# Attention normalised in place in its PSUM bank, and one DMA transpose of a graph's probabilities instead of two

### What does this kernel compute?

```python
h = relu(layernorm(x)); x = x + layer0(h)      # 64 x 128 x 384, float32
h = relu(layernorm(x)); x = x + layer1(h)

# layer 0
q, k, v = heads(h @ Wq + bq), heads(h @ Wk + bk), heads(h @ Wv + bv)
scores = where(adj > 0, q @ k.T / sqrt(32) + beta * adj, -9e15)
out = softmax(scores) @ v
# layer 1
q, k, v = heads(h @ Wq.T), heads(h @ Wk.T), heads(h @ Wv.T + bv)
scores = q @ k.T / sqrt(384) + 2 * adj
out = (softmax(scores) @ v) @ Wo.T + bo        # a row whose scores are all zero gives 0
```

### What was edited?

Three things are changed.

- The normalised attention of layer 1 is written back into `ps_o`, where its sums stand, instead of into `ps_turn` (only the last eight graphs keep `ps_turn`). `attend` of the next graph then waits until the low part of the attention has been read from `ps_o`, and `turn_rows` no longer waits for it.
- The high and low parts of a graph's probabilities are turned by one DMA transpose of 128x3072, issued in the step in which the low part was issued. Before, the high part was issued one step earlier, by itself.
- In the steps of layer 1 the order within a step changes. ScalarE does `attn_high` ahead of `qk_high` and `values_high`. VectorE does `values_low`, `guard`, `normalise`, `rows_low`, `attn_low`, `qk_low`, where it did `rows_low`, `guard`, `normalise`, `values_low`, `qk_low`, `attn_low`.

```diff
--- before.py
+++ after.py
@@ -108,7 +108,6 @@
         ps_o = bank("ps_o")
         ps_turn = bank("ps_turn")
         zero_top = ps_o[:, HEADS * VW + 4:HEADS * VW + 4 + HEADS]
-        attn = ps_turn[:, 0:D]
         hidden = ps_s[:, 0:2, UNITS * P:(UNITS + 1) * P]
 
         s_w = [sem(f"s_w{n}") for n in range(RING)]
@@ -193,6 +192,12 @@
 
             return ps_qk if j == 0 else ps_o if t < BG else ps_v
 
+        def attn_of(k):
+
+            if k + LATE >= PASSES:
+                return heads(ps_turn[:, 0:D])
+            return heads(ps_o[:, 0:HEADS * VW])[:, :, 0:HD]
+
         def turned(k):
 
             return ps_s[:, k % BG, 0:D] if k < 2 * BG else ps_turn[:, 0:D]
@@ -267,18 +272,17 @@
                 sp.nop(nofuse=True)
                 sp.dma_start(rows_out[layer][at], y[:, k % RING, :]).then_inc(s_store[k % RING], DMA)
 
-            def turn_probs(k, part, first, last):
-
-                sp.wait_ge(first, k + 1)
-                sp.nop(nofuse=True)
-                sp.wait_ge(last, k + 1)
-                sp.nop(nofuse=True)
+            def turn_probs(k):
+
+                for split in (s_hi_first, s_hi_last, s_lo_first, s_lo_last):
+                    sp.wait_ge(split, k + 1)
+                    sp.nop(nofuse=True)
                 if k >= 2:
 
                     sp.wait_ge(s_o, k - 1)
                     sp.nop(nofuse=True)
-                sp.dma_start_transpose(probsT[:, k % 2, part], probs[:, k % 2, part].rearrange("p h k -> p (h k)")) \
-                    .then_inc(s_probsT[k % 2], DMA)
+                sp.dma_start_transpose(probsT[:, k % 2].rearrange("p a h q -> p (a h) q"),
+                                       probs[:, k % 2].rearrange("p a h q -> p (a h q)")).then_inc(s_probsT[k % 2], DMA)
 
             def turn_attn(k):
 
@@ -327,9 +331,7 @@
                 if layer_of(t - LATE) == 1:
                     turn_attn(t - LATE)
                 if layer_of(t - LOW) is not None:
-                    turn_probs(t - LOW, 1, s_lo_first, s_lo_last)
-                if layer_of(t - EXP) is not None:
-                    turn_probs(t - EXP, 0, s_hi_first, s_hi_last)
+                    turn_probs(t - LOW)
 
             program(step)
             for n in range(RING):
@@ -568,7 +570,7 @@
                 act.wait_ge(s_exp_last, k + 1)
                 if k >= 2:
 
-                    act.wait_ge(s_probsT[k % 2], 2 * DMA * (k // 2))
+                    act.wait_ge(s_probsT[k % 2], DMA * (k // 2))
                 nc.scalar.activation(probs[:, k % 2, 0, SHIFTED:HEADS], scores[:, k % RING, SHIFTED:HEADS, :], ACT.Copy) \
                     .then_inc(s_hi_last, 1)
 
@@ -584,7 +586,7 @@
                 if layer_of(k - 2) == 1:
 
                     act.wait_ge(s_attnT[k % 2], DMA * ((k - GRAPHS) // 2))
-                nc.scalar.activation(attn16[:, k % 2, 0, :], attn, ACT.Copy).then_inc(s_attn_hi, 1)
+                nc.scalar.activation(heads(attn16[:, k % 2, 0, :]), attn_of(k), ACT.Copy).then_inc(s_attn_hi, 1)
 
             act.wait_ge(s_consts, 4)
             nc.scalar.activation(one_exp[:, :], log_scale[:, :], ACT.Exp).then_inc(s_one_exp, 1)
@@ -628,11 +630,11 @@
                     if exps:
                         exp_first(t - EXP)
                 else:
+                    if late == 1:
+                        attn_high(t - LATE)
                     if layer_of(t) == 1:
                         qk_high(t, 0)
                         values_high(t)
-                    if late == 1:
-                        attn_high(t - LATE)
                     if layer_of(t) == 1:
                         qk_high(t, 1)
                     if exps:
@@ -770,7 +772,7 @@
                     if layer_of(k - 1) == 1:
 
                         dve.wait_ge(s_attn_lo, k - GRAPHS)
-                    nc.vector.tensor_tensor(heads(attn), sums, r, ALU.mult).then_inc(s_attn, 1)
+                    nc.vector.tensor_tensor(attn_of(k), sums, r, ALU.mult).then_inc(s_attn, 1)
                 else:
                     dve.wait_ge(s_recip, k + 1)
                     if k >= RING:
@@ -781,7 +783,7 @@
             def attn_low(k):
 
                 dve.wait_ge(s_attn_hi, k - GRAPHS + 1)
-                nc.vector.tensor_tensor(attn16[:, k % 2, 1, :], attn, attn16[:, k % 2, 0, :],
+                nc.vector.tensor_tensor(heads(attn16[:, k % 2, 1, :]), attn_of(k), heads(attn16[:, k % 2, 0, :]),
                                         ALU.subtract).then_inc(s_attn_lo, 1)
 
             def finish(k):
@@ -874,18 +876,18 @@
                 else:
                     if late is not None:
                         reciprocals(t - LATE)
-                    if layer_of(t + SPLIT) is not None:
-                        rows_low(t + SPLIT)
+                    if layer_of(t) == 1:
+                        values_low(t)
                     if late == 1:
                         guard(t - LATE)
                     if late is not None:
                         normalise(t - LATE)
-                    if layer_of(t) == 1:
-                        values_low(t)
+                    if layer_of(t + SPLIT) is not None:
+                        rows_low(t + SPLIT)
+                    if late == 1:
+                        attn_low(t - LATE)
                     if layer_of(t) == 1:
                         qk_low(t, 0)
-                    if late == 1:
-                        attn_low(t - LATE)
                     if layer_of(t + STAT) is not None:
                         statistics(t + STAT)
                     if layer_of(t) == 1:
@@ -985,14 +987,14 @@
 
             def attend(k):
 
-                pe.wait_ge(s_probsT[k % 2], 2 * DMA * (k // 2 + 1))
+                pe.wait_ge(s_probsT[k % 2], DMA * (k // 2 + 1))
                 if layer_of(k) == 1:
                     pe.wait_ge(s_v_lo, k + 1 - GRAPHS)
 
                 if layer_of(k - 1) == 0:
                     pe.wait_ge(s_y, k)
                 elif layer_of(k - 1) == 1:
-                    pe.wait_ge(s_attn, k - GRAPHS)
+                    pe.wait_ge(s_attn if k - 1 + LATE >= PASSES else s_attn_lo, k - GRAPHS)
                 for h in range(HEADS):
                     for m, (a, b) in enumerate(((0, 0), (0, 1), (1, 0))):
                         ins = nc.tensor.matmul(ps_o[:, VW * h:VW * (h + 1)], probsT[:, k % 2, a, h, :],
@@ -1008,9 +1010,6 @@
                 elif k > 2 * BG:
 
                     pe.wait_ge(s_hT_lo, k)
-                if layer_of(k - TURN - LATE) == 1:
-
-                    pe.wait_ge(s_attn_lo, k - TURN - LATE + 1 - GRAPHS)
                 turn(h_rows[:, k % 2, :], turned(k)).then_inc(s_hT, 1)
 
             def project_out(k):
```

### Where does the old version spend its time?

One profiled execution on the slowest core, in us unless ns is written; L12 is line 12 of the kernel. 1 busy time (PEld: TensorE's weight loads), 2 busy tenths in 40 slices (PEclk: granted clock), 3 DMA queues, 4 the chain that ended last, 5 costly groups with the idle time before them and its releaser, 6 DMA issues.

```text
span 1007.5 us, 38534 instructions
## 1 busy us (share of the span) xinstructions
PE 943.3 (94%) x13696; PEld 620.2 (62%) x13696; DVE 856.2 (85%) x4428; ACT 871.3 (86%) x1865; POOL 893.4 (89%) x920
## 2 busy tenths in 40 slices
PE   5899999999999999998889999999999999999865
PEld 2456666666666666665556666666666666666532
DVE  5589999999989999987788988998989998888762
ACT  4599999999999999988888888888888888888761
POOL 3679999999999999989999999999999999999981
PEclk9899999999999999999999999999999999999977
DMA  9159999999999999998799999999999999998985
GB/s 305 39 103 180 190 191 196 200 191 185 196 189 189 186 202 188 185 182 163 152 180 181 184 174 193 184 186 178 179 187 191 185 177 180 167 163 156 160 176 115
DMA packets 510594, 179.00 MB, mean 178 GB/s; under 512 B 458306, under 2 KB 510404, under 8 KB 510404
## 3 DMA queue, kind: packets, MB, share of 16 engines
q1 hardware_dynamic: 510404, 176.56, 92.6%
HBM read 38.08 MB, written 25.17 MB: 63 GB/s over the span
## 4 chain that ended last, share of the span: by engine, by line
PE 38%; ACT 22%; POOL 14%; issue 13%; DVE 6%; DMA 6%; SPq 1%; DVEq 0%; POOLq 0%; ACTq 0%
PE ps_v L920 17%; PE ps_qk L920 11%; ACT scores L557 9%; DMA probsT<-probs 5%; PE ps_o L998 5%; ACT scores L564 5%; ACT probs L578 4%; POOL probs L411 4%; POOL probs L417 4%; POOL scores L398 3%; DVE vals L684 3%; PE ps_s L982 3%; ACT hT L521 2%; PE ps_turn L911 2%; POOL y L423 1%
## 5 line engine op out<-in xcount | busy, mean ns | idle before, releaser
L723 DVE CUSTOM_DVE_ANT_0 scores<-ps_s,bias 128x128 f32<-128x128 f32 x1536 | 342.1, 285 | 1.2 <-issue 0.8
L920 PE MATMUL ps_qk<-hT,w 128*128 128x512 f16 x1152 | 271.2, 381 | 0.0
L557 ACT ACTIVATE scores<-scores,log_top 128x128 f32<-128x128 f32 x768 | 237.3, 392 | 1.4 <-POOL log_top L405 0.2
L417 POOL TENSOR_TENSOR probs<-scores,probs 128x768 f16<-128x768 f32 x128 | 210.6, 1645 | 8.7 <-ACT probs L572 3.5
L411 POOL TENSOR_TENSOR probs<-scores,probs 128x768 f16<-128x768 f32 x128 | 211.1, 1650 | 5.5
L920 PE MATMUL ps_v<-w,hT 128*128 128x384 f16 x1152 | 211.1, 329 | 0.0
L398 POOL TENSOR_TENSOR scores<-scores,top 128x768 f32<-128x768 f32 x128 | 188.2, 1470 | 10.3 <-DVE top L723 10.0
L920 PEld LDWEIGHTS ps_qk<-hT,w 128*128 128x128 f16 x1152 | 113.3, 98 | 123.9 <-issue 2.8
L920 PE MATMUL ps_v<-hT,w 128*128 128x256 f16 x1116 | 142.9, 273 | 17.1 <-DVE vals L684 12.0
L920 PEld LDWEIGHTS ps_v<-w,hT 128*128 128x128 f16 x1152 | 113.5, 99 | 65.7 <-issue 2.7
L998 PE MATMUL ps_o<-vals,probsT 128*128 128x33 f16 x4608 | 137.5, 178 | 14.4 <-DMA probsT<-probs 13.0
(11 more groups left out here) (74 smaller groups left out, 1347.5 us busy)
## 6 DMA issues: line engine op xcount, KB each, us to landing
xin<-in_x_dram SPq DMA_DIRECT2D x64, 192.0 KB, 3.3
x<-y SPq DMA_DIRECT2D x64, 192.0 KB, 3.5
xin<-x SPq DMA_DIRECT2D x64, 192.0 KB, 3.1
out_dram<-y SPq DMA_DIRECT2D x64, 192.0 KB, 3.6
adj_in<-in_adj_dram SPq DMA_DIRECT2D x32, 256.0 KB, 3.8
probsT<-probs SPq DMA_TRANSPOSE x256
scores<-in_L_gnn_Wv_dram SPq DMA_DIRECT2D x2, 576.0 KB, 6.4
scores<-in_L_gnn_Wq_dram SPq DMA_DIRECT2D x2, 576.0 KB, 6.4
```

Of the source, the lines that this page charges most:

```text
L417: nc.gpsimd.tensor_tensor(probs[:, k % 2, 1, SHIFTED:HEADS], scores[:, k % RING, SHIFTED:HEADS], probs[:, k % 2, 0, SHIFTED:HEADS], ALU.su ...
L557: ins = nc.scalar.activation(t, t, ACT.Exp, bias=log_top[:, k % RING, j:j + 1])
L723: ins = nc.vector.tensor_tensor_reduce(scores[:, k % RING, h, :], ps_s[:, j, P * u:P * (u + 1)], bias[:, k // BG % 2, k % BG, :], SCALES[l ...
L920: ins = nc.tensor.matmul(dst, stationary(a, t), moving(b, t), start=(row is None and t == 0 and n == 0), stop=(t == KT - 1 and n == 2))
```

### How fast was the old version?

| what | before |
|---|---|
| time, median of 3 | 1007.21 us (1006.39 to 1008.24) |
| the profiled execution | 1009.2 us, span 1007.5 us, granted clock 0.981 |
| busy share of the span | PE 94%, DVE 85%, ACT 86%, POOL 89% |
| DMA packets, 16 engines | 92.6% of the span, mean 178 GB/s |
| chain that ended last, by engine | PE 38%, ACT 22%, POOL 14%, issue 13%, DVE 6%, DMA 6% |
| 60 to 260 us (layer 0) | PE 198.97, ACT 195.74, POOL 188.10, DVE 183.33 us busy of 200 |
| 530 to 750 us (layer 1) | PE 217.07, POOL 204.76, DVE 198.46, ACT 192.83 us busy of 220 |
| weight load of `ps_v` waits for DVE `vals` (L684), 530 to 940 us | 13.5 us in 49 waits, longest 0.3 |
| `ps_o` matmuls wait for DMA `probsT`, whole span | 13.0 us in 11 waits, longest 3.6 |
| `attnT<-attn`, a transpose of 128x768, issue to landing | 3.7 us median |

### What was predicted before the run?

TensorE was taken to bound most of both layers. From 1007.2 us, 14 gained in layer 1, 8 lost in layer 0 and 3 in fill and drain gave 1004 us, range 990 to 1020.

### Faster or slower?

New time over old: 1.030, so slower.

The changed kernel took 1039.38 us (median of 4, 1035.92 to 1042.53), the kernel before 1007.73 us beside it. The ratio is 1.030, with a 95% interval of 1.027 to 1.033: slower by 3%. The profiled execution of the changed kernel took 1035.92 us, its span is 1034.2 us, which is 26.7 us more than before.

The account below looks back on a forecast made before the run.

Parts of the forecast that it names:

- Layer 1 gains 0.25 us in each of some 58 steps, 14 us: Layer 1: values first in VectorE's order let TensorE follow on directly, about 0.25 us in some 58 steps, 14 us gained.
- The idle time printed at the weight load, 0.28 us: Layer 1: TensorE's next weight load idled 0.28 us for VectorE's value bias, a wait said to come in nearly every step.
- Normalising in place costs nothing: Layer 1: the low part ends about half a microsecond before the next graph's attention matmuls start, so the tie costs nothing.
- The transpose of 128x3072 lands in 5.9 us: Layer 0: the merged transpose should take about 5.9 us, 1.5 us more, beyond what most steps spare.
- the step over half the size: Layer 0: going from a half transpose to 128x3072 was to add 1.5 us.
- The half had been put at 4.4: Layer 0: a half transpose took 4.42 and 5.30 us from issue to use on the chain.
- the 0.7 us for 768 more columns: Transposes: attention's 128x768 lands in 3.7 us, so each 768 more columns were to cost about 0.7 us.
- A late attention comes back to attention three steps later: Layer 0: late attention delays scores, spreading the excess over about three steps: 0.13 us a step over 60 steps, 8 us lost.
- Fill and drain lose 3 us: Fill and drain: the transpose stands on the chain several times there, some 3 us lost.
- The strongest way to the other side: Layer 0 pays the whole 1.5 us, 0.4 us in 60 steps, 24 us; layer 1's gain stays; 1020 us; slower 0.33.

### Why was the prediction right or wrong?

The measured time, 1039.4 us, lies above the predicted 1004 us and above the range up to 1020. The direction was wrong: faster was the likelier case, and the kernel is 3% slower.

The main cause is that all of a graph's probabilities are turned after the last of its low parts is ready, where the high half used to be turned a step earlier. The transposes now land 5.9 us after their issue (median) where those of half the size took 3.9 in the kernel with the two put back, and attention waits for them. With the two transposes put back alone the kernel took 1002.4 us; with both halves kept as separate instructions but both issued late it took 1032.2. With one late transpose of three quarters of the size, which leaves out the low part of six of the twelve heads, it took 1004.7.

- *Layer 1 gains 0.25 us in each of some 58 steps, 14 us, as the values no longer wait behind the low part of the rows.* The mechanism is right, the term was too large. The period went from 7.98 to 7.81 us, 0.17 us, which is 8 us over 46 steps. The idle time printed at the weight load, 0.28 us, is not all wait: some 0.1 us between the score matmuls' weight loads and the next ones stay when nothing is waited for. And the late transpose took 5.3 us of it back: 7 of the 46 steps waited for it.
- *Normalising in place costs nothing, though attention then waits for the low part of the one before.* Borne out as far as was tested: with the two transposes put back, TensorE's attention matmuls wait for nothing but the transposes between 530 and 900 us, 0.9 us in all, and the kernel is 0.6% faster than before. This and the new orders were not run apart.
- *The transpose of 128x3072 lands in 5.9 us.* The figure is right, 5.9 us is the median, but with some luck: the step over half the size was put at 1.5 us, and it was 2.0 (3.9 to 5.9). The half had been put at 4.4, from a transpose that stood on the chain, and the 0.7 us for 768 more columns from that and the 3.7 us of the attention's transpose; the fastest landings give 0.9. In layer 0 the median was 6.2, and on the chain they took 5.5 to 8.0.
- *A late attention comes back to attention three steps later, so the loop spreads the surplus: 0.13 us a step, 8 us in layer 0.* This is the step that failed. By its 0.13 us a step over three steps, it took the surplus over the slack to be about 0.4 us a loop. The loop that binds is four steps long, since GpSimd's normaliser comes once in four graphs, and it was never added up: transpose 6.6, TensorE from attention to the next values 3.1, ScalarE 2.8, then VectorE's aggregate and the normaliser, and 12 us of GpSimd for two steps. One such turn took 27.8 us where TensorE needs 26.2, so 0.40 us a step (nine of 13 turns took 27.3 to 27.8, the others more), and layer 0 lost 23.2 us. GpSimd has little room in it: with its residual sum cut from 1.00 to 0.25 us a step, layer 0 got 8.5 of the 23.2 us back, and no more: a turn over VectorE's maxima, without the normaliser, then stood on the chain and took 27.4 us.
- *Fill and drain lose 3 us.* The term was too small: the drain lost 6.5 us, and the fill nothing. In the drain transposes stand on the chain one after another: four of 5.45 to 5.48 us and one of 7.13, where three of 3.67 to 3.84 stood.
- *The strongest way to the other side, 0.4 us in every step of layer 0, ends at 1020 us.* That is the rate that came, but the case kept the full 14 us of layer 1, the drain at 3 us, and a chance of only one in three.

By the profiled spans: 23.2 in layer 0, 0.6 between the layers, -2.5 in layer 1 (-7.8 and +5.3), 6.5 in the drain, and -1.1 at both ends make 26.7 us, the difference of the spans. The medians lie 31.7 us apart, as the profiled execution was the fastest of the changed kernel. TensorE's busy time rose by 7 us and its granted clock fell from 0.981 to 0.969. In layer 0 the clock has little part: from graph 0 to 56 it was full before, and now it is full but for two stretches, 190 to 200 and 270 to 280 us, with a mean of 0.83 in each. As an estimate from this, that is 1.7 us of work at full clock each, at most 3.4 of the 23.2 us. In both, TensorE had just waited for a transpose that landed in 8.0 and in 7.3 us. In the last 61 us the mean granted clock was 0.64, and 0.74 before; how much of the drain's loss that made was not tested.

### What carries over to other kernels?

Merging two transfers makes the later one longer, and it takes with it the part that was ready early. Before merging, measure how long after the last input is ready the consumer starts, and compare that slack with the landing time at the new size: here the kernel took 1002.4 us with two transposes, 1004.7 with a late landing of 4.6 us, and 1039.4 with one of 5.9. If the consumer's lateness feeds back to the engines that make the input, add up the whole loop over the longest period of the program (here four graphs, for the normaliser), and take none of the other engines to be free. In a queue that issues in order, a transfer also waits for what stands ahead of it, so an extra small piece can cost as much as it saves: with a quarter turned early and three quarters late the kernel took 1033.5 us, with the three quarters late alone, and the rest not turned at all, 1004.7.

### What did the runs show of the hardware?

The fastest landings of a DMA transpose from issue were 2.7 us for 128x768 float16, 3.6 for 128x1536, 4.5 for 128x2304 and 5.4 for 128x3072: 1.8 us and some 0.9 us for each 768 columns. The 196,608 bytes of such a piece in 0.9 us are 218 GB/s. The Trainium skill, page "DMA: Bandwidth & Descriptors", section "Latency and other measured facts", gives an effective 261 GB/s for one kernel's DMA transposes with a non-contiguous middle dimension. The 218 GB/s of this case are lower, and here the measurement decides.

The time that the queue spent on issuing one grew unevenly: at least 1.2, 1.3, 2.4 and 3.5 us for the four sizes. One of 128x3072 holds the queue for 3.5 us at best, and two of 128x1536, at the best time of one, would take 2 x 1.27 = 2.54 us. Back to back in the kernel that issued both halves late they took more, at least 3.1 us and 3.5 at the median, against 3.9 at the median for the one.
